# Relational layers of a graph kernel: fp32 operands split in two single-pass parts, three products for one

**Profiler page.** How to read it: one execution, slowest core, us unless ns; L and a number is a source line. 1 busy time by engine, 2 the same in 40 slices (tenths; PEclk the granted TensorE clock), 3 DMA queues, 4 the chain that set the end, 5 groups by cost and what they waited for, 6 DMA issues and landing times. The chain is left out here.

```text
span 2027.9 us, 25969 instructions
## 1 busy us (share of the span) xinstructions
PE 1570.4 (77%) x7691; PEld 1185.3 (58%) x7692; DVE 1051.1 (52%) x2866; ACT 534.4 (26%) x1112; POOL 652.7 (32%) x463
## 2 busy tenths in 40 slices
PE   5777698989817965558999979719884899997465
PEld 3654475766617963335767757618772466666454
DVE  6999887878662323232322357612212588881111
ACT  3655233343302310200000003301100266652000
POOL 2544056576544454612000000020002477750001
PEclk8999798989858987779999979859986899998577
DMA  7940541313157964206585610046762466650365
GB/s 277 355 138 0 189 149 2 85 2 85 1 200 234 341 192 62 43 6 203 202 232 202 215 42 1 0 158 208 254 196 69 129 201 201 201 157 22 108 219 184
DMA packets 165282, 292.40 MB, mean 144 GB/s; under 512 B 82982, under 2 KB 121106, under 8 KB 154954
## 3 DMA queue, kind: packets, MB, share of 16 engines
q1 hardware_dynamic: 74842, 234.15, 33.9%
q0 software_dynamic: 89920, 52.89, 12.4%
q10 hardware_dynamic: 432, 4.22, 0.5%
HBM read 239.16 MB, written 51.63 MB: 143 GB/s over the span
## 5 line engine op out<-in xcount | busy, mean ns | idle before, releaser
L792 POOL DMA_INDIRECT cells<-cell_add,cell x165 | 333.2, 2020 | 337.6 <-DMA cells<-cell_add,cell 126.8
L1613 POOL DMA_INDIRECT edge_rows<-node_tables,e_srci x168 | 166.4, 991 | 99.2 <-issue 50.5
L1733 PE MATMUL psum<-rgcn_all_h,rgcn_cells 125*125 125x256 f32 x800 | 175.5, 381 | 9.0 <-DVE rgcn_cells L1690 9.0
L1733 PEld LDWEIGHTS psum<-rgcn_all_h,rgcn_cells 125*125 125x125 f32 x800 | 151.2, 189 | 35.6 <-issue 13.2
L1106 POOL DMA_INDIRECT sorted_tokens<-xn,slot x20 | 24.9, 1243 | 422.2 <-POOLq L1024 399.1
L635 PE MATMUL psum<-kT,q_halves 128*125 128x313 f32 x352 | 121.5, 433 | 3.5 <-PEq L804 2.3
L2282 DVE TENSOR_TENSOR edge_pre<-psum,edge_rows 128x512 f32<-128x512 f32 x168 | 112.4, 683 | 9.1 <-PE psum L2187 9.0
L1982 PE MATMUL psum<-moe_tokens,moe_first 128*114 128x128 f32 x816 | 100.0, 286 | 15.9 <-DMA moe_first<-in_moe_first 12.3
L519 PE MATMUL psum<-const,xn 125*128 125x125 f32 x100 | 24.0, 422 | 113.9 <-DVE xn L575 109.4
L1982 PEld LDWEIGHTS psum<-moe_tokens,moe_first 128*114 128x114 f32 x816 | 97.7, 190 | 20.9 <-DMA moe_first<-in_moe_first 17.4
L1115 POOL DMA_INDIRECT moe_back<-sorted_results,slot x15 | 18.4, 1227 | 275.7 <-DMA sorted_results<-moe_y 271.8
(11 more groups left out here) (454 smaller groups left out, 3311.9 us busy)
## 6 DMA issues: line engine op xcount, KB each, us to landing
cells<-zeros SPq DMA_DIRECT2D x2, 12500.0 KB, 60.9
rgcn_cells<-cells SPq DMA_DIRECT2D x40, 625.0 KB, 3.9
rgcn_more_cells<-cells SPq DMA_DIRECT2D x40, 625.0 KB, 5.1
moe_first<-in_moe_first SPq DMA_DIRECT2D x17, 1369.0 KB, 15.2
moe_first<-in_moe_first SPq DMA_DIRECT2D x17, 1030.0 KB, 8.6
pairs<-key_rows SPq DMA_DIRECT2D x12, 1375.0 KB, 10.6
moe_second<-in_moe_second SPq DMA_DIRECT2D x12, 1152.0 KB, 7.0
moe_wd<-in_moe_down SPq DMA_DIRECT2D x12, 1152.0 KB, 7.8
```

What stands on the lines that cost most here:

```text
L792: k.nc.gpsimd.indirect_dma_start(out=k.cells[n % 2], out_offset=bass.IndirectOffsetOnAxis(ap=k.cell[:, n:n + 1], axis=0), in_=k.cell_add[: ...
L1613: k.nc.gpsimd.indirect_dma_start(out=rows[:, :], out_offset=None, in_=table, in_offset=bass.IndirectOffsetOnAxis(ap=index[:, n:n + 1], axi ...
L1733: m = t.matmul(P[0:NP, 4 + b // 2, (b % 2) * D:(b % 2 + 1) * D], near[u % 4][0:NP, r * NODES + b * NP:r * NODES + (b + 1) * NP], ah[j % 2] ...
```

**Starting point.**

- time, median of 3 (lowest to highest): 2031.52 us (2024.0 to 2035.09)
- profiled execution: own time, span: 2029.77 us, 2027.9 us
- TensorE busy (PE), weight loads (PEld): 77%, 58% of the span
- VectorE (DVE), ScalarE (ACT) busy: 52%, 26%
- relational layers, first projection to last sum: about 909 to 1178 us of the span
- products of the layers (L1733): 800 passes, 175.5 us busy, 9.0 us idle before them
- granted TensorE clock, 960 to 1045 us: 1.00

**Computes.**

```python
# 625 nodes, 20625 edges, 8 relations, D = 256, two layers; norm: one weight per edge
for l in range(2):
    W = jnp.einsum('rb,bio->rio', coeff[l], basis[l])
    all_h = jnp.einsum('ni,rio->rno', h, W)
    msg = all_h[etype, src] * norm
    agg = jax.ops.segment_sum(msg, dst, num_segments=625)
    h = agg + bias[l]
    if l < 1:
        h = jax.nn.relu(h)
```

**Modification.** The sum of the cells and the projected rows are each written as two parts of type fp32r, which TensorE takes in a single pass. ScalarE writes the first part (a copy rounded to fp32r), VectorE the second (the value less the first part). Each fp32 product becomes three products of parts: first by first, first by second, second by first. The parts of the cells have two buffers each; the buffers for the loaded cells of the first table go from four to three, and both loads of a unit now wait for the split of the unit three before. The projected rows are split by six instructions of VectorE per block where it had two copies, which stand between the addition and the subtraction of a block's first unit. The bias rows move to a buffer shared with another stage.

```diff
@@ -1625,14 +1625,17 @@
     with ExitStack() as st:
         k.stack = st
         w = k.rgcn_w
-        ah = [k.sb(f"{name}_all_h{s}", [NP, RELS * D]) for s in range(2)]
-        near = [k.sb(f"{name}_cells{s}", [128, W]) for s in range(4)]
+        ah = [[k.sb(f"{name}_all_h{s}_{n}", [NP, RELS * D], F32R) for n in range(2)] for s in range(2)]
+        near = [k.sb(f"{name}_cells{s}", [128, W]) for s in range(3)]
+        cells = [[k.sb(f"{name}_part{s}_{n}", [NP, W], F32R) for n in range(2)] for s in range(2)]
         far = [k.sb(f"{name}_more_cells{s}", [128, W]) for s in range(3)]
-        brow = k.sb(f"{name}_bias", [1, 2 * D])
+        brow = k.brow
         loaded, products, left_copied, right_copied, whole, cells_ready, cells_used, taken = (
             k.sem(f"{name}_{s}") for s in ("loaded", "products", "left_copied", "right_copied", "summed", "cells_ready",
                                            "cells_used", "weights_taken"))
-        near_loaded = [k.sem(f"{name}_near_loaded{s}") for s in range(4)]
+        near_loaded = [k.sem(f"{name}_near_loaded{s}") for s in range(3)]
+        high_ready, added = k.sem(f"{name}_high_ready"), k.sem(f"{name}_added")
+        high_products = [k.sem(f"{name}_high_products{s}") for s in range(2)]
         far_loaded = [k.sem(f"{name}_far_loaded{s}") for s in range(3)]
         with nc.Block() as block:
 
@@ -1646,11 +1649,9 @@
                     j, q = u // 4, u % 4
                     part = [table.rearrange("(n c) o -> n (c o)", n=ROWS)[j * NP:j * NP + 128, q * W:(q + 1) * W]
                             for table in k.cells]
-                    if u >= 4:
-                        sp.wait_ge(cells_used, u - 3)
-                    sp.dma_start(near[u % 4][:, :], part[0]).then_inc(near_loaded[u % 4], 16)
                     if u >= 3:
                         sp.wait_ge(cells_ready, u - 2)
+                    sp.dma_start(near[u % 3][:, :], part[0]).then_inc(near_loaded[u % 3], 16)
                     sp.dma_start(far[u % 3][:, :], part[1]).then_inc(far_loaded[u % 3], 16)
                 if l == 0:
                     sp.wait_ge(taken, 1)
@@ -1663,12 +1664,23 @@
 
             @block.scalar
             def _(act):
-                for n in range(0, units, 2):
-                    act.wait_ge(products, n + 1)
-                    if n >= 8:
-                        act.wait_ge(cells_used, n - 7)
-                    nc.scalar.activation(ah[n // 4 % 2][:, (n % 4) * 512:(n % 4 + 1) * 512], P[0:NP, n % 4, :],
-                                         ACT.Copy).then_inc(left_copied, 1)
+                def copy_left(j):
+
+                    for n in (4 * j, 4 * j + 2):
+                        act.wait_ge(products, n + 1)
+                        if n >= 8:
+                            act.wait_ge(cells_used, n - 7)
+                        nc.scalar.activation(ah[j % 2][0][:, (n % 4) * 512:(n % 4 + 1) * 512], P[0:NP, n % 4, :],
+                                             ACT.Copy).then_inc(high_products[0], 1)
+
+                copy_left(0)
+                for u in range(units):
+                    act.wait_ge(added, u + 1)
+                    if u >= 2:
+                        act.wait_ge(cells_used, u - 1)
+                    nc.scalar.activation(cells[u % 2][0][:, :], near[u % 3][0:NP, :], ACT.Copy).then_inc(high_ready, 1)
+                    if u % 4 == 0 and u // 4 + 1 < NB:
+                        copy_left(u // 4 + 1)
 
             @block.vector
             def _(dve):
@@ -1676,21 +1688,32 @@
 
                 def copy_right(j):
 
-                    for n in (4 * j + 1, 4 * j + 3):
-                        dve.wait_ge(products, n + 1)
+                    for n in range(4 * j, 4 * j + 4):
+                        q, part = n % 4, slice((n % 4) * 512, (n % 4 + 1) * 512)
+                        if q % 2:
+                            dve.wait_ge(products, n + 1)
+                            if n >= 8:
+                                dve.wait_ge(cells_used, n - 7)
+                            v.tensor_copy(ah[j % 2][0][:, part], P[0:NP, q, :]).then_inc(high_products[1], 1)
+                        dve.wait_ge(high_products[q % 2], 2 * j + q // 2 + 1)
                         if n >= 8:
                             dve.wait_ge(cells_used, n - 7)
-                        v.tensor_copy(ah[j % 2][:, (n % 4) * 512:(n % 4 + 1) * 512], P[0:NP, n % 4, :]
-                                      ).then_inc(right_copied, 1)
+                        v.tensor_tensor(ah[j % 2][1][:, part], P[0:NP, q, :], ah[j % 2][0][:, part].bitcast(F32),
+                                        ALU.subtract).then_inc(right_copied if q % 2 else left_copied, 1)
 
                 copy_right(0)
                 for u in range(units):
-                    dve.wait_ge(near_loaded[u % 4], 16 * (u // 4 + 1))
+                    dve.wait_ge(near_loaded[u % 3], 16 * (u // 3 + 1))
                     dve.wait_ge(far_loaded[u % 3], 16 * (u // 3 + 1))
-                    v.tensor_tensor(near[u % 4][0:NP, :], near[u % 4][0:NP, :], far[u % 3][0:NP, :], ALU.add
-                                    ).then_inc(cells_ready, 1)
+                    v.tensor_tensor(near[u % 3][0:NP, :], near[u % 3][0:NP, :], far[u % 3][0:NP, :], ALU.add
+                                    ).then_inc(added, 1)
                     if u % 4 == 0 and u // 4 + 1 < NB:
                         copy_right(u // 4 + 1)
+                    dve.wait_ge(high_ready, u + 1)
+                    if u >= 2:
+                        dve.wait_ge(cells_used, u - 1)
+                    v.tensor_tensor(cells[u % 2][1][:, :], near[u % 3][0:NP, :], cells[u % 2][0][:, :].bitcast(F32),
+                                    ALU.subtract).then_inc(cells_ready, 1)
                 dve.wait_ge(whole, 1)
                 for b in range(NB):
                     sums = P[0:NP, 4 + b // 2, (b % 2) * D:(b % 2 + 1) * D]
@@ -1730,10 +1753,12 @@
                         pe.wait_ge(cells_ready, u + 1)
                         for r in range(UNIT):
                             for b in range(NB):
-                                m = t.matmul(P[0:NP, 4 + b // 2, (b % 2) * D:(b % 2 + 1) * D],
-                                             near[u % 4][0:NP, r * NODES + b * NP:r * NODES + (b + 1) * NP],
-                                             ah[j % 2][:, (UNIT * q + r) * D:(UNIT * q + r + 1) * D], start=False,
-                                             stop=False, skip_group_check=True)
+                                at = slice(r * NODES + b * NP, r * NODES + (b + 1) * NP)
+                                h = slice((UNIT * q + r) * D, (UNIT * q + r + 1) * D)
+                                for x, y in ((0, 0), (0, 1), (1, 0)):
+                                    m = t.matmul(P[0:NP, 4 + b // 2, (b % 2) * D:(b % 2 + 1) * D],
+                                                 cells[u % 2][x][:, at], ah[j % 2][y][:, h], start=False, stop=False,
+                                                 skip_group_check=True)
                         m.then_inc(cells_used, 1)
                 for q in range(3):
                     m = t.matmul(P[0:NP, 4 + q, :], k.zeros16[:, 0:NP], k.zeros16[:, :], start=False, stop=True)
```

**After the run.** Slower: a run takes 0.79% more time than it did.

The changed kernel took 2044.41 us (median; 2029.67 to 2050.6), against 2025.91 us for the kernel before, measured beside it. The ratio is 1.0079, 95% interval 1.0046 to 1.0111: slower by 9 to 22 us (16 us by the ratio itself; the medians lie 18.5 us apart). The profiled execution took 2044.19 us, with a span of 2042.4 us.

The account below looks back on a forecast made before the run. Each unit's 4.2 us chain, over TensorE's 3.6, and a 3.1 us wait per block were to bound the relational layers; 15 us over the blocks plus the first layer's later start gave about 17 us slower: 2048 us, 2030 to 2066.

Parts of the forecast that it names:

- 15 us for eight blocks: Relational layers: four blocks with a projection in each layer, each 26.2 us, 2 more than 24.3; 15 us in all.
- The products get cheaper: TensorE's aggregation: three single-pass products 0.36 us instead of 0.44 for one fp32 product, freeing 30 us over 40 units.
- Each unit has a chain that nothing overlaps: Each unit's addition 1.46, ScalarE copy about 1.2, subtraction 1.46 and hand-offs: 4.2 us, over TensorE's new 3.6.
- The subtraction of a block's first unit stands behind the six copies and subtractions of the next projected rows: On VectorE in each block with a following projection; TensorE waits 3.1 us after its own projection.
- A block of 26.2 us: Relational block with projection: 3.1 + 3 x 4.2 + 3.6 + 6.9 = 26.2 us, 2 more than 24.3.
- The last block of a layer, without a projection, stays at 17 us: Fifth block of each relational layer: no projection, so its time stays at 17 us.
- The first layer's first product comes 5.5 us later: First layer's start: six operations of 0.69 and 1.46 delay the first product some 5.5 us, 2 already counted in the block.
- The start of the second layer costs only the wait: Second layer, first projection to first product: no separate term given; only the 3.1 us wait per block was forecast.
- The way to the other side: Relational layers: chain overlaps better, TensorE stays the limit, most of its 30 us come through, about 2005 us; faster by over 0.5%: 0.12.

**Why the prediction was right, and which of its steps were off.**

The prediction was 17 us slower, 2048 us; the change measured 16 us slower (ratio 1.0079, 1.0046 to 1.0111), 2044.41 us. The main cause of the outcome: the split stands on VectorE in an order that leaves TensorE waiting. With the same instructions, and only the copies and subtractions of the projected rows moved behind a block's second unit on VectorE and ScalarE, the kernel took 2013.69 us, 0.9929 times the kernel before (0.9894 to 0.9964), and a block (one projection and the four units behind it) fell from 26.1 to 21.3 us.

That the forecast lies within 1 us of the ratio's 16 us is in part luck. The costs that the prediction names, 15 us for eight blocks and 3.5 us more for the start of the first layer, add up to 18.5 us and not to the 17 that it states, and the profile shows costs that it did not have, told below.

- **The products get cheaper.** Right in kind; the size was somewhat off. The forecast was 30 us to gain. Without waits, in a run with VectorE's subtractions left out, a single-pass product took 0.123 us, three 0.370 against 0.432 us for one in fp32: 10 x 0.062 x 40 units = 25 us. That run took 2000.44 us, 0.987 times the kernel before. The Trainium skill ("TensorE: Matmul & The Clock Gate", Back-to-back issue gap) lists 262 cycles for 256 columns as the isolated gap, by estimate 0.109 us at 2.4 GHz, and says that in a stream of weight load and product both set the spacing; the trace's 0.123 us, with a weight load for each product, lies above the isolated figure.
- **Each unit has a chain that nothing overlaps.** Right: addition, copy and subtraction were forecast at 4.2 us and took 4.15 us (starts 1090.95 to 1095.10), because VectorE subtracts a unit before it adds the next.
- **The subtraction of a block's first unit stands behind the six copies and subtractions of the next projected rows.** Right: 3.1 us of wait forecast, 2.97 us measured, because VectorE works in its written order. The Trainium skill ("PSUM — Partial Sum Buffer", Engine vs sequencer instructions) calls ScalarE's and VectorE's queues strict first-in, first-out; the trace agrees, as the subtraction of a first unit starts at 1089.59 us, behind the last of the six of 1088.98 us, though its cells had been added since 1079.5 us and copied by ScalarE at 1080.8 us.
- **A block of 26.2 us.** Measured 26.06 to 26.21 us in four of six blocks. The other two took 27.3 and 27.5 us, 2.7 us together that the prediction did not have: after the 3 us wait TensorE ran their first products at half clock (below).
- **The last block of a layer, without a projection, stays at 17 us.** It became 0.8 us shorter, 16.5 us against 17.3: its units stand 4.15 us apart.
- **The first layer's first product comes 5.5 us later.** This term was too small: it came 7.4 us later. ScalarE copies the first unit's cells ahead of its two banks of projected rows, so VectorE waits for it before its first row operation, as the opening of the first layer shows (start us, us, engine, what ended the idle time):

```profile
938.57 1.25 ACT L1681 ACTIVATE rgcn_part<-rgcn_cells 125x1250 fp32r<-125x1250 f32 x1 [19.25 <-DVE rgcn_cells L1708]
939.72 1.06 ACT L1673 ACTIVATE rgcn_all_h<-psum 125x512 fp32r<-125x512 f32 x2
940.34 0.69 DVE L1701 TENSOR_TENSOR rgcn_all_h<-psum,rgcn_all_h 125x512 fp32r<-125x512 f32 x1 [1.80 <-ACT rgcn_all_h L1673]
...
944.19 1.45 DVE L1715 TENSOR_TENSOR rgcn_part<-rgcn_cells,rgcn_part 125x1250 fp32r<-125x1250 f32 x1
...
945.78 16.51 PE L1759 MATMUL psum<-rgcn_all_h,rgcn_part 125*125 125x256 f32 x120 [12.21 <-DVE rgcn_part L1715]
```

  The 1.80 us are the missing part: VectorE's idle time until ScalarE's copy.
- **The start of the second layer costs only the wait.** This was implied, and missed: from its first projection to its first product the layer took 5.9 us longer, 3.0 of them the wait and 2.9 projections at a lower granted clock.
- **The way to the other side** was that the chain overlaps better than read and TensorE stays the limit, about 2005 us. The changed kernel did not do that; the kernel with the row operations moved went part of that way, 2013.69 us against 2030.06 us for the kernel before. So the chain of 4.15 us over 3.7 us of products is no limit of its own: a block's four chains and six row operations make 4 x 4.15 + 4.1 = 20.7 us by the rows, below the 21.3 us that TensorE needs, if two units can be made ready during the projection. Where no projection follows, in the last block of a layer, the chain does set the pace (4.15 us per unit in both orders).

In the profiled execution the relational stage, from its first projection to the first product of the attention stage, is 23 us longer (310.2 against 287.1 us), more than the 16 us of the ratio and just above its interval (22 us). The stretches behind it varied by up to 8 us among five profiles with the same code there, so the single profile does not settle the rest of that difference.

**What to carry to other kernels.**

When operands are split for cheaper products, write down the helper engines' work per unit in their program order, with every wait on the other helper, and set it against the new, shorter time of the product; a chain that was hidden before need not be now. Then ask what each engine does while the bottleneck engine works on something else: here the same instructions were worth 16 us lost or 14 us gained (0.9929 of 2030 us) by whether the first two units of a block were made ready ahead of an operation that has to wait for the projection. An instruction that waits for the bottleneck engine should not stand ahead of one that the bottleneck engine waits for.

**What the hardware showed that I had not expected.**

A wait of 3 us cost more than 3 us in some blocks. The granted clock of TensorE (1.00 is 2.4 GHz, 0.50 is 1.2 GHz) in stretches of the changed kernel, behind the wait of the third and fourth block of the first layer; the columns are the stretch, its length, busy time of PE, PEld, DVE, ACT and POOL with instructions, the granted clock, DMA share, GB/s:

```profile
998.00:1002.00 4.00, 3.81 (x18) 3.84 (x19) 2.69 (x3) 1.25 (x1) 0.00 (x0) 0.50 0.74 240
1002.00:1006.00 4.00, 4.00 (x26) 4.00 (x26) 1.56 (x2) 1.15 (x1) 0.00 (x0) 0.70 0.88 295
1006.00:1010.00 4.00, 4.00 (x36) 4.00 (x35) 2.83 (x2) 1.10 (x2) 0.00 (x0) 1.00 0.59 185
...
1025.50:1030.00 4.50, 4.48 (x21) 4.50 (x22) 3.19 (x3) 1.25 (x1) 0.00 (x0) 0.50 0.79 280
```

After 2.97 us without a product the first products ran at the lower level, and these two blocks took 27.3 and 27.5 us instead of 26.06 to 26.21. The same wait did not always do this. In three other blocks the clock was lower for a part of the first unit only, as from 1117 to 1121 us, and in two it stayed at full, as from 1091.2 to 1095.2 us:

```profile
1091.20:1095.20 4.00, 3.77 (x30) 3.56 (x30) 2.68 (x3) 1.25 (x1) 0.00 (x0) 1.00 0.79 269
...
1117.00:1121.00 4.00, 3.74 (x19) 3.77 (x20) 2.69 (x3) 1.25 (x1) 0.00 (x0) 0.57 0.70 238
```

The three took no longer for it: 16.06 to 16.09 us from the first product to the next projection, against 16.08 us for the block that starts at 1091.18 us, as the next unit comes only 4.15 us after the first. What makes the difference between the blocks is not shown.

The projections that open the second layer ran at 0.89 of full clock before and at 0.92 with the subtractions left out, and at 0.81 in the changed kernel, 0.73 with the row operations behind the second unit and 0.77 with them behind the first. The first two had no idle time on TensorE in the last block of the first layer; the other three waited 0.16 to 0.39 us ahead of each of its units. Five profiles show this together; no run took those waits alone away, so it is not shown that they are the cause.
